# Attention and router kernel: eleven single-bank maximum units and three score banks in place of seven units on three banks and two, unrolled batches, rope preparation moved over three quads

**Profiler page.** The page is one execution under the profiler, slowest core; times in us unless marked ns, Lnnn a source line. Parts: engine busy times, 40 slices in busy tenths (PEclk is TensorE's granted clock), DMA queues, the critical chain, the costliest instruction groups (busy, mean ns, idle before and its releaser), DMA issues.

```text
span 570.9 us, 10648 instructions
## 1 busy us (share of the span) xinstructions
PE 487.2 (85%) x3385; PEld 247.7 (43%) x3385; DVE 358.0 (63%) x717; ACT 275.8 (48%) x487; POOL 271.4 (48%) x471
## 2 busy tenths in 40 slices
PE   4889968878997897889999789979999698996884
PEld 1344434424443353344456345543355355463432
DVE  4987476897685587468556575575645544572642
ACT  2456501545463556365545365544544445552670
POOL 4522000229787888684336532663226622464350
PEclk9989975888897899699999899997899879996997
DMA  5498300249237435645734648442755616243363
GB/s 152 121 279 257 98 2 1 83 137 291 78 112 229 112 110 169 198 124 154 259 106 98 155 142 250 105 100 71 241 167 96 143 51 168 50 113 76 98 194 105
DMA packets 86819, 78.43 MB, mean 137 GB/s; under 512 B 11344, under 2 KB 74500, under 8 KB 86664
## 3 DMA queue, kind: packets, MB, share of 16 engines
q1 hardware_dynamic: 76912, 73.87, 43.8%
q0 software_dynamic: 6656, 3.38, 4.9%
q10 hardware_dynamic: 3208, 0.64, 0.6%
HBM read 39.06 MB, written 43.38 MB: 144 GB/s over the span
## 4 chain that ended last, share of the span: by engine, by line
PE 58%; DVE 13%; issue 7%; DMA 7%; POOL 7%; ACT 4%; ACTq 2%; SPq 1%; POOLq 0%; DVEq 0%
PE bank L1061 11%; PE bank L1049 8%; PE a_pair L1028 8%; DVE rmax L536 6%; PE bank L1101 6%; PE bank L1108 5%; PE bank L1010 4%; PE bank L985 4%; POOL probs L803 3%; PE a_pair L1030 3%; DMA rope<-ffn_rows 2%; ACTq L882 2%; ACT probs L909 2%; PE a_lone L1028 2%; DMA K<-qk_dram 2%
## 5 line engine op out<-in xcount | busy, mean ns | idle before, releaser
L909 ACT ACTIVATE probs<-bank 128x512 f32<-128x512 f32 x320 | 187.2, 598 | 219.2 <-PE bank L1049 203.7
L803 POOL TENSOR_SCALAR_AFFINE_SELECT probs<-probs 128x256 f32<-128x256 f32 (+1 forms) x320 | 131.8, 494 | 221.7 <-ACT probs L909 220.4
L536 DVE TENSOR_REDUCE rmax<-a_pair 128x2 f32<-128x1024 f32 (+2 forms) x128 | 147.7, 1154 | 86.3 <-PE a_pair L1030 84.6
L1049 PE MATMUL bank<-Q,K 74*128 74x512 bf16 (+3 forms) x512 | 122.2, 317 | 4.5 <-ACT probs L909 2.3
L1061 PE MATMUL bank<-probs,vaug 128*32 128x512 f32 (+3 forms) x1024 | 105.7, 490 | 17.0 <-POOL probs L803 17.0
L1028 PE MATMUL a_pair<-K,Q 72*128 72x512 bf16 (+2 forms) x320 | 92.4, 350 | 26.4 <-DVE rmax L536 18.7
L536 DVE TENSOR_REDUCE rmax<-a_lone 128x1 f32<-128x384 f32 (+1 forms) x96 | 57.4, 598 | 66.7 <-PE a_lone L1030 66.0
L1049 PEld LDWEIGHTS bank<-Q,K 74*128 74x128 bf16 x512 | 44.6, 102 | 97.5 <-issue 58.9
L775 POOL DMA_INDIRECT slot_rows<-xrow,slot x64 | 64.2, 1003 | 13.6 <-issue 13.6
L1030 PE MATMUL a_pair<-maskb,identb 128*128 128x128 bf16 x320 | 69.7, 231 | 0.0
L1028 PEld LDWEIGHTS a_pair<-K,Q 72*128 72x128 bf16 x320 | 32.6, 102 | 63.7 <-DVE rmax L536 33.4
(11 more groups left out here) (133 smaller groups left out, 494.9 us busy)
## 6 DMA issues: line engine op xcount, KB each, us to landing
qk_dram<-parts SPq DMA_DIRECT2D x48, 384.0 KB
Q<-qk_dram SPq DMA_DIRECT2D x32, 288.0 KB
K<-qk_dram SPq DMA_DIRECT2D x32, 288.0 KB
o_dram<-osb SPq DMA_DIRECT2D x28, 256.0 KB
ffn_rows<-zrow SPq DMA_DIRECT2D x9, 256.0 KB, 4.4
slot_rows<-zrow SPq DMA_DIRECT2D x8, 264.0 KB, 5.2
dsp<-slot_rows SPq DMA_DIRECT2D x8, 264.0 KB, 5.7
res<-in_L_attn_x_dram SPq DMA_DIRECT2D x8, 256.0 KB, 3.0
```

The lines of the kernel that those rows point to most:

```text
L536: v.tensor_reduce(rmax[:, j % 2, :].rearrange("p (h t) -> p h t", t=TS)[:, heads[0]:heads[-1] + 1, qt], base[:, 0:len(heads) * step].rearr ...
L803: p.affine_select(out=tile, in_=tile, compare_op=ALU.is_ge, fill=0.0, base=0, pattern=pattern, channel_multiplier=-1).then_inc(s["probs_ma ...
L909: a.activation(probs[:, j % 2, u * 512:(u + 1) * 512], bank_b[u % 2][:], ACT.Exp, scale=SCALE).then_inc(s["exp_done"], 1)
L1049: ins = t.matmul(bank_b[u % 2][:, c:c + w], K[0:BROWS, j, h, kt * P:(kt + 1) * P], Q[0:BROWS, j, h, kt * P:S], start=True, stop=True)
```

**Starting point.**

| what | value |
| --- | --- |
| median of 3 runs | 572.69 us (571.37 to 573.23) |
| profiled execution, its own time | 572.69 us |
| its span in the trace | 570.9 us |
| PE busy | 487.2 us (85%), 3385 matmuls |
| DVE busy | 358.0 us (63%) |
| ACT busy | 275.8 us (48%) |
| POOL busy | 271.4 us (48%) |
| granted clock, mean | 0.912 |
| chain that ended last, by engine | PE 58%, DVE 13%, issue 7%, DMA 7%, POOL 7%, ACT 4% |

**Computes.**

```python
xn = _layernorm(x)
q, k, v = ...                    # xn @ Wq, Wk, Wv, split into 16 heads of 8
q = _apply_rope(q); k = _apply_rope(k)
scores = jnp.einsum('bhqd,bhkd->bhqk', q, k) / dk ** 0.5
attn = jax.nn.softmax(jnp.where(causal, scores, -jnp.inf), axis=-1)
attn_out = jnp.einsum('bhqk,bhkd->bhqd', attn, v) ... @ Wo
...
logits = jax.nn.relu(xn @ rw1 + rb1) @ rw2 + rb2
vals, ids = jax.lax.top_k(logits, 2);  probs = jax.nn.softmax(vals)
disp = zeros.at[ids_f, pos_c].add(xr * keep)            # 8 experts x 512 slots
h = jax.nn.relu(einsum('enc,ech->enh', disp, ew1) + eb1)
eo = einsum('enh,ehc->enc', h, ew2) + eb2
y = (eo[ids_f, pos_c] * (probs_f * keep)).sum over the 2 choices
out = x + attn_out + y
```

**Modification.**

- The loop over batches 4 and 5 goes; all batches are written out.
- First scores: 11 units of at most 512 columns on two single banks replace 7 units of up to 1024 columns on a pair and a lone bank; the columns in all are the same. Second scores rotate over three banks, and wait for the exponential three units back, not two.
- Q and K of batch 1 are prepared in the prologue; in batch b those of b+2 are, with the rope products in quad 0 and the splits over quads 0 to 2. Before, both of batches 1 and 2 were prepared during batch 0.
- The first negated maximum moves from DVE to ACT; it and the row loads come later in the quad.
- PE issues each step's projection and expert work behind the scores of the step, and the expert turn and hidden tiles one step later. POOL's indirect stores of an expert come after step 7, not step 5, of quads 2 and 3.
- SP's order changes: the next batch's slot loads stand ahead of the gather, and the stores of the parts stand later.

```diff
 
-    AUNITS = [(3, (0, 1)), (0, (0, 1, 2, 3)), (3, (2, 3)), (2, (0,)), (1, (0, 1, 2, 3)), (2, (1,)), (2, (2, 3))]
+    AUNITS = [(3, (0,)), (2, (0,)), (1, (0, 1)), (0, (0, 1, 2, 3)), (3, (1,)), (2, (1,)), (1, (2, 3)), (2, (2,)),
+              (3, (2,)), (2, (3,)), (3, (3,))]
     NA = len(AUNITS)
-    A_AT = [0, 1, 2, 4, 5, 7, 8]
+    A_AT = [0, 1, 2, 3, 4, 5, 5, 6, 7, 8, 9]
...
-        a_pair = ctx.enter_context(nc.psum_tensor("a_pair", [P, 1024], F32))
-        a_lone = ctx.enter_context(nc.psum_tensor("a_lone", [P, 512], F32))
-        banks = [ctx.enter_context(nc.psum_tensor(f"bank{i}", [P, 512], F32)) for i in range(5)]
-        bank_a = [a_pair[:, 0:512], a_pair[:, 512:1024], a_lone[:, 0:512]]
-        bank_b = banks[0:2]
-        bank_o = banks[2]
-        bank_proj = banks[3]
...
+        banks = [ctx.enter_context(nc.psum_tensor(f"bank{i}", [P, 512], F32)) for i in range(8)]
+        bank_a = banks[0:2]
+        bank_b = banks[2:5]
+        bank_o = banks[5]
+        bank_proj = banks[6]
+        bank_misc = banks[7]
 
...
-            def body(b, experts):
+            def body(b):
                 last = is_last(b)
+                prep = prepared(b)
                 e = 2 * (b - EXPERT_FROM)
                 load_xv(b)
-                if begun(b):
+                if b > 0:
                     next_slot(b - 1, 3)
-                else:
-                    load_slot(b, 3)
-                if experts:
+                    store_o(b - 1, 2)
+                if has_experts(b):
                     load_expert(e, 0)
-                prep = prepared(b, 0)
-                if prep is not None:
-                    store_parts(prep, 0)
-                if begun(b):
+                if not last:
+                    next_slot(b, 0)
+                if b > 0:
                     store_o(b - 1, 3)
                     finish_gather(b - 1)
-                else:
-                    store_parts(prep, 1)
-                if not last:
-                    next_slot(b, 0)
-                if begun(b) and prep is not None:
-                    store_parts(prep, 1)
-                if not begun(b):
-                    store_parts(prepared(b, 1), 0)
-                if experts:
+                    finish_loads(b - 1)
+                if has_experts(b):
                     load_expert(e + 1, 1)
-                if begun(b):
-                    finish_loads(b - 1)
                 if last:
-
                     sp.wait_ge(s["eo_added"], 16 * TS * E)
                     sp.wait_ge(s["rope_sum"], 2 * B)
                     load_ffn(0)
                     load_ffn(1)
-                else:
-                    store_o(b, 0)
                 if not last:
                     next_slot(b, 1)
-                if not begun(b):
-                    store_parts(prepared(b, 1), 1)
-                if begun(b):
+                    store_o(b, 0)
+                if prep is not None:
+                    store_parts(prep, 0)
+                if b > 0:
                     store_recip(b - 1)
+                if prep is not None:
+                    store_parts(prep, 1)
+                if b > 0:
                     spread_recip(b - 1)
+                    load_recip(b - 1)
                 if last:
                     load_ffn(2)
                     load_ffn(3)
                 else:
+                    next_slot(b, 2)
                     store_o(b, 1)
-                if begun(b):
-                    load_recip(b - 1)
-                if not last:
-                    next_slot(b, 2)
-                    store_o(b, 2)
...
-            for j in range(3):
+            for j in range(QUADS):
                 load_slot(0, j)
-            sequences(body, sp)
+            store_parts(1, 0)
+            store_parts(1, 1)
+            for b in range(B):
+                body(b)
...
-                qt, heads, n, base, step = a_unit(a)
+                n = NA * g + a
+                qt, heads = AUNITS[a]
...
-                wait_first(dve, s["dve_passed"], s["a_ready"], NA * g + a + 1)
+                dve.wait_ge(s["a_ready"], n + 1)
                 v.tensor_reduce(rmax[:, j % 2, :].rearrange("p (h t) -> p h t", t=TS)[:, heads[0]:heads[-1] + 1, qt],
-                                base[:, 0:len(heads) * step].rearrange("p (h n) -> p h n", n=step)[:, :, 0:n],
+                                bank_a[n % 2][:, 0:len(heads) * keys].rearrange("p (h n) -> p h n", n=keys),
                                 AXX, ALU.max).then_inc(s["rowmax_done"], 1)
...
-                dve.wait_ge(s["mt_ready"], g + 1)
-                at_least(dve, m_loaded[(j + 2) % 4], 32 * b + (32 if j > 1 else 0))
-                v.tensor_scalar(negm[:, j % 2, 0, :], bank_misc[0:16, 0:P], -1.0, None, ALU.mult).then_inc(s["negm_ready"], 1)
-                dve.wait_ge(s["negm_ready"], 2 * g + 1)
+                dve.wait_ge(s["neg_first"], g + 1)
...
+            ROPES_AT = {(0, 2): (0, 0), (0, 4): (0, 1), (0, 7): (1, 0), (0, 9): (1, 1)}
+            SPLITS_AT = {(0, 5): (0, 0), (1, 0): (1, 0), (1, 3): (0, 1), (1, 5): (1, 1), (1, 8): (0, 2), (2, 1): (1, 2)}
...
-                        if a == 1 and j < 3:
-                            neg_max(b, j + 1)
-                        elif a == 1 and not last:
-                            neg_max(b + 1, 0)
-                        if prep_before is not None and a in (0, 2):
-                            split(prep_before, 1, 1 + a // 2)
+                        if a == 4 and j < 3:
+                            neg_rest(b, j + 1)
+                        elif a == 4 and not last:
+                            neg_rest(b + 1, 0)
                         if prep is not None:
-                            if a in (0, 2, 4, 5):
-                                i = (0, 2, 4, 5).index(a)
-                                ropes(prep, i // 2, i % 2)
...
             router(1)
-            for w in range(2):
-                for k in range(2):
-                    ropes(0, w, k, bank_a[1 + k])
-                split(0, w, 0)
-            for k in range(1, 3):
+            for b in range(2):
                 for w in range(2):
-                    split(0, w, k)
-            with dve.Fori(2, B - 2) as b:
+                    for k in range(2):
+                        ropes(b, w, k, (bank_a[1], bank_b[2])[k])
+                    split(b, w, 0)
+                router(b + 2)
+                for w in range(2):
+                    split(b, w, 1)
+                if b == 1:
+                    router(4)
+                for w in range(2):
+                    split(b, w, 2)
+            for b in range(5, B):
                 router(b)
-            router(B - 2)
-            router(B - 1)
             for a in range(3):
                 rowmax(0, 0, a)
...
-                        if experts and (j, u) == (2, 5):
+                        if has_experts(b) and (j, u) == (2, 7):
                             expert_back(e, 0)
-                        if experts and (j, u) == (3, 5):
+                        if has_experts(b) and (j, u) == (3, 7):
                             expert_back(e + 1, 1)
 
...
+            def neg_first(b, j):
+
+                g = QUADS * b + j
+                act.wait_ge(s["mt_ready"], g + 1)
+                at_least(act, m_loaded[(j + 2) % 4], 32 * b + (32 if j > 1 else 0))
+                a.activation(negm[:, j % 2, 0, :], bank_misc[0:16, 0:P], ACT.Copy, scale=-1.0).then_inc(s["neg_first"], 1)
...
+            PARTS_AT = {(0, 8): (0, 0), (1, 2): (1, 0), (1, 5): (0, 1), (1, 7): (1, 1)}
...
+                        a.activation(probs[:, j % 2, u * 512:(u + 1) * 512], bank_b[n % 3][:], ACT.Exp, scale=SCALE).then_inc(s["exp_done"], 1)
                         if u == 3:
+                            if j < 3:
+                                neg_first(b, j + 1)
+                            elif not last:
+                                neg_first(b + 1, 0)
+                        if u == 5:
                             if j < 3:
                                 load_max(b, j + 1)
                             elif not last:
                                 load_max(b + 1, 0)
+                        if has_experts(b) and j in (1, 2):
+                            if u == 5:
+                                turn_rows(e + j - 1)
...
-                at_least(pe, s["rowmax_done"], NA * g + (0, -1, 1, 2, 3, 4, 5)[a])
+                n = NA * g + a
+                bank = bank_a[n % 2]
+                qt, heads = AUNITS[a]
+                keys = P * (qt + 1)
+                at_least(pe, s["rowmax_done"], n - 1)
                 if a == 0:
                     pe.wait_ge(slot_loaded[j], 32 * (b + 1))
                 for i, h in enumerate(heads):
-                    t.matmul(base[:, i * step:i * step + n], Q[0:MROW, j, h, qt * P:(qt + 1) * P],
-                             K[0:MROW, j, h, 0:n], start=True, stop=False)
```

(138 more changed lines are left out.)

79 lines of the change are left out of this document (34 added, 45 removed).

**Predicted.** The prediction took TensorE to bound the kernel, busy for 487 of 571 us. From 572.7 us it took 21 us off and put 18 us on, for about 569.5 us, range 557 to 584.

**Outcome.** Change in run time: +5.7%.

The changed kernel took 608.46 us (601.12 to 608.85, 4 runs) beside 572.96 us for the kernel before. The ratio is 1.0571, with a 95% interval of 1.0465 to 1.0678: slower by 35.5 us between the medians, by some 33 us by the ratio, which goes by means.

The account below looks back on a forecast made before the run.

Parts of the forecast that it names:

- Rope products and splits no longer crowd one quad: Row-maximum waits of TensorE, 18.7 us: less crowding and a first-score bank free after a shorter reduction take 8 us off.
- the expert turn gets one more step of lead: 5 us off: TensorE's 7.0 us of waits for turned expert rows: one more step of lead takes 5 us off.
- The POOL term: POOL's indirect stores start two steps later, the quad's last mask comes some 2.3 us later for 8 experts: +16 us.
- The slot loads: SP issues the next slot loads before the gather and part stores, so 7.7 us of TensorE waits should go.
- The prologue: Batch 0 loses one of two preparations, about 4 us off; the prologue gains that work, 4 us on.
- DVE's 20 us more: Splitting the wide reductions adds 0.15 us each, some 20 us to DVE, mostly in its idle time: +2 us.
- leaves its columns alone, so at most about 84 us of idle time can move: TensorE, busy for 487 of 571 us, keeps its columns, so only about 84 us of idle time can move.
- the strongest way to the other side: DVE's additional 20 us and shallower first-score buffering raise row-maximum waits; with the full POOL delay about 582 us.

**Why the prediction was wrong.**

The forecast was 569.5 us, about 21 us saved and 18 us added; measured were 608.5 us, slower by 5.7%.

**The main cause** is where three pieces of side work stand in the orders of DVE and POOL; the banks, the unit sizes and the unrolling come to no measurable cost in sum. With the rope product and the negation moved one step earlier on DVE, POOL's expert stores two steps earlier, and the prologue's splits ahead of a router part, the changed kernel took 568.1 us beside 567.4 us for the kernel before, a ratio of 1.0009 (0.9936 to 1.0081) in place of 1.0571. Without the prologue's move, but with the other two, the ratio was 1.0183 (1.0056 to 1.0310).

**The step that failed** is the pricing of DVE's side work: "Rope products and splits no longer crowd one quad", 8 us off the row-maximum waits, and "the expert turn gets one more step of lead: 5 us off". It priced the load of DVE and the distance of TensorE's own items, and never asked behind which row maximum each DVE item would stand. The change puts the first rope product behind maximum 2, though TensorE's second projection stands in step 2, and the second half of the negation behind maximum 4, though the expert turn stands in step 4. Each time TensorE waits for DVE to reduce a unit of that same step: the rope waits went from 4.0 to 9.7 us and 10.7 us of waits for the negation are new, 8 times 1.3 us. In the trace the negation's input from ACT was ready at 287.4 us, DVE came to it at 288.93 us behind the reduction of the step's own unit, and TensorE went on at 289.35 us after standing for 1.76 us. With only these two items one step earlier, the kernel took 588.7 us where the changed one stands at 599.8 us (its ratio of 1.0571 times the 567.4 us of the kernel before in those runs), so they are worth some 11 us. The savings named did come, but smaller: the waits for row maxima fell by 3.4 us, not 8, and those for the turned rows by 3.0 us, not 5.

**The POOL term was of the right kind and near the right size.** Forecast were 16 us for stores that begin two steps later and so hold back the quad's last masks. Putting them back in the changed kernel saved 13 us (586.9 us beside the same 599.8 us, mask waits 23.7 to 12.2 us); putting only this lateness into the kernel before cost it some 13 us (ratio 1.0246, 1.0126 to 1.0366; mask waits 17.0 to 26.9 us). The forecast had each expert's last mask 2.3 us later; the mask waits grew by 1.2 to 1.4 us for each of the 8 experts, so the near agreement of the sum is in part luck.

**The slot loads** were read rightly: 7.7 us of waits are gone. Against them the waits for the loads of the negated maxima, which the change puts later in the quad, rose from 1.6 to 5.0 us, and no term of the forecast stands for that. A gain is there, hidden under the rest: with all three pieces of side work moved, TensorE is idle for 567.5 - 493.4 = 74.1 us, 9.6 us less than before, and the four batches with experts take 251.0 us in place of 257.5 us. But TensorE is also busy for 6.2 us more at the same mean clock of 0.912, 4.7 us of it ahead of the first exponential; why isn't shown. So of the 21 us forecast as saved, nothing measurable was left in the time even without the late items and the late stores.

**The prologue** was put at no net change against batch 0 (4 us on, 4 us off). It grew by 9.6 us, and batch 0 got 2.6 us longer, not shorter; neither side of that exchange came as forecast. One part is again an order: ACT holds the router's hidden tile behind casts that need DVE's splits, and DVE does these after its own router part, for one wait of 6.7 us. With these splits ahead of the router part the first exponential started at 96.3 and 97.7 us in two traces, beside 101.4 to 102.3 us in four traces without. So some 5 us of the growth are the order's. The 5.0 us that are left with all three moves lie near the 4 us forecast for the moved work. In time the prologue's order alone changed nothing that can be measured (601.3 us, ratio 1.0564).

**DVE's 20 us more** for splitting the wide reductions did not come. The 352 small reductions take 217.3 us in place of 147.7 + 57.4 = 205.1 us for 224 larger ones, 12 us more; the whole engine rose by 1.4 us, mostly since ACT took over the first half of the negation (32 instructions, 8.6 us of DVE before). The term was of no account.

**TensorE's busy time** was put at no change ("leaves its columns alone, so at most about 84 us of idle time can move"), and that failed too: with the same matmuls it was busy for 20.9 us more. The mean granted clock fell from 0.912 to 0.883; with two levels, 1.2 and 2.4 GHz, this is 570.9 x 0.088 x 2 = 100 us at the lower one before and 606.6 x 0.117 x 2 = 142 us after. The Trainium skill ("TensorE: Matmul & The Clock Gate", section "HAM oscillation — how this bites in real kernels") puts the penalty at the lower-clock time times one half, an estimate of (142 - 100) / 2 = 21 us. That it meets the 20.9 us is luck. With the three pieces of side work moved, the clock was back at 0.912 (567.5 x 0.088 x 2 = 100 us at the lower level) and TensorE still busy for 493.4 us, so 14.7 us go with the clock where the Trainium skill's rule gives 21 us, and the other 6.2 us do not.

The late items and late stores made most of the loss as idle time: moving them took TensorE's idle time from 98.5 to 74.1 us, 24.4 us less, and its busy time down by the 14.7 us. These two traces come from different sets of runs, in which the kernel before took 573.0 and 567.4 us, so a few us of the difference can be the set's. What joins idle time and clock is open: in the kernel before with late stores TensorE was idle for 92.6 us, 8.9 us more than before, and its clock was 0.916 to 0.928 beside 0.924 to 0.927 for the kernel before in those runs.

The range was too narrow above for the same reasons: the strongest way to the other side was said to be more work for DVE and the shallower buffering of first scores, with the full delay on POOL, at 582 us. The first two are what the runs clear in sum (waits for row maxima of 17.0 us with the three pieces moved, 18.7 us before).

**What to carry to other kernels.**

When in-order engines hand work round step by step, write down for each side item which main item it stands behind on its own engine, and in which step its reader stands; an item placed behind work of the reader's own step is a full stop of the reader, however idle the engine is on average (DVE was busy for 59% here). Moving two such items by one step was worth some 11 us here and a block of slow stores by two steps some 13 us, while the new banks, unit sizes and unrolling came to nothing measurable in sum. Long bursts, like 7 us of indirect stores, want to start where the rest of their engine's queue still has time to drain before its next reader.

**What the runs showed of the hardware that was not expected.**

The mean granted clock differs between executions of one and the same kernel, and the time follows it: the changed kernel took 601.12 us at 0.898 and 608.3 to 608.85 us at 0.883 to 0.885. A kernel's time at the 1% level can't be told from its waits alone.

TensorE's busy time for one and the same work moves with the mean granted clock. Over the traces of the changed kernel and its variants it was 508.1 us at 0.883, 502.3 at 0.893, 497.6 at 0.907, 493.2 at 0.910, 493.4 at 0.912 and 493.8 at 0.916. The kernel before was busy for 487.2 us at 0.912, and for 481.8 us at 0.923 with late stores. So a part of any difference in busy time can be the clock of the one execution that was profiled, and traces are best compared at like clocks.

How much of a loss is idle time and how much is clock isn't settled for the late POOL stores. In the kernel before they cost some 13 us, with 8.9 us more idle time, at a clock that hardly fell (0.916 to 0.928 beside 0.924 to 0.927). Taken back out of the changed kernel they gave some 13 us by the ratios, while idle time was down by 11.0 us (98.5 to 87.5) and busy time by 10.5 us (508.1 to 497.6) between the two traces. Those traces belong to different sets of runs with clocks of their own, so the 10.5 us can't be put down to the stores alone.
